# Two of 62 columns of a graph gather fetched row by row from SyncE and ScalarE

**Profile.** The page is one execution under the profiler, slowest core; times in us unless marked ns, Lnnn a source line. Parts: engine busy times, 40 slices in busy tenths (PEclk is TensorE's granted clock), DMA queues, the critical chain, the costliest instruction groups (busy, mean ns, idle before and its releaser), DMA issues.

```text
span 6175.7 us, 43265 instructions
## 1 busy us (share of the span) xinstructions
PE 717.5 (12%) x3385; PEld 432.8 (7%) x3385; DVE 2639.0 (43%) x5728; ACT 1484.5 (24%) x3620; POOL 4581.9 (74%) x4852
## 2 busy tenths in 40 slices
PE   1111111111100311111101110040000000000002
PEld 0000000000000200000000000030000000000002
DVE  5444444444444534333333433353333433334335
ACT  2111111111111322222222222222222222222222
POOL 5777777777776677777777777767777777777776
PEclk9999999999999655555555555575555555555556
DMA  4333333333333566666666666666666666666665
GB/s 133 108 105 108 108 105 108 106 108 108 105 106 101 161 216 213 214 215 211 216 211 216 213 213 211 209 192 212 216 213 214 214 212 216 212 215 214 210 211 165
DMA packets 377886, 1087.36 MB, mean 176 GB/s; under 512 B 94085, under 2 KB 146698, under 8 KB 377850
## 3 DMA queue, kind: packets, MB, share of 16 engines
q0 software_dynamic: 206720, 529.51, 30.7%
q1 hardware_dynamic: 147914, 537.81, 21.7%
q10 hardware_dynamic: 23216, 19.67, 1.2%
HBM read 554.47 MB, written 532.15 MB: 176 GB/s over the span
## 4 chain that ended last, share of the span: by engine, by line
POOL 72%; issue 24%; POOLq 1%; DMA 1%; DVE 1%; ACT 0%; PE 0%; SPq 0%; ACTq 0%; DVEq 0%
POOL ring L309 70%; POOL ring L340 2%; POOLq L306 1%; POOLq L303 0%; DVE agg L618 0%; ACT mm_ps L887 0%; DVE z_sum L625 0%; DMA ring<-features,index_stage 0%; DMA running_max_log<-ring 0%; PE mm_ps L774 0%; DMA ring<-running_max_log,end_row 0%; DMA ring<-x 0%; POOLq L317 0%; DVE stats L375 0%; DMA running_max_log<-patch,patch_row 0%
## 5 line engine op out<-in xcount | busy, mean ns | idle before, releaser
L309 POOL DMA_INDIRECT ring<-features,index_stage x4689 | 4433.6, 946 | 1492.3 <-issue 1455.5
L547 DVE SCALAR_TENSOR_TENSOR mm_ps<-back_ps,restart,ring 128x256 f32<-128x256 f32 (+1 forms) x783 | 350.5, 448 | 2888.3 <-DMA ring<-features,index_stage 2888.3
L832 ACT ACTIVATE ring<-back_ps 128x512 f32<-128x512 f32 (+1 forms) x780 | 410.0, 526 | 3587.3 <-DVE mm_ps L547 3587.3
L695 PE MATMUL mm_ps<-wr,h_turned 128*128 128x256 f32 (+1 forms) x500 | 224.9, 595 | 3004.3 <-ACT h_turned L851 3004.3
L832 ACT ACTIVATE ring<-carry_ps 128x512 f32<-128x512 f32 (+2 forms) x783 | 411.1, 525 | 508.1 <-DVE back_ps L547 508.1
L832 ACT ACTIVATE ring<-mm_ps 128x512 f32<-128x512 f32 (+1 forms) x783 | 411.6, 526 | 413.1 <-DVE carry_ps L547 413.1
L547 DVE SCALAR_TENSOR_TENSOR carry_ps<-mm_ps,restart,ring 128x256 f32<-128x256 f32 (+1 forms) x783 | 350.7, 448 | 113.6 <-DVE mm_ps L547 13.1
L547 DVE SCALAR_TENSOR_TENSOR back_ps<-carry_ps,restart,ring 128x256 f32<-128x256 f32 (+1 forms) x780 | 349.5, 448 | 111.9 <-DVE carry_ps L547 6.8
L547 DVE SCALAR_TENSOR_TENSOR mm_ps<-mm_ps,restart,ring 128x256 f32<-128x256 f32 (+1 forms) x783 | 350.7, 448 | 107.8 <-DVE mm_ps L547 7.0
L547 DVE SCALAR_TENSOR_TENSOR back_ps<-back_ps,restart,ring 128x256 f32<-128x256 f32 (+1 forms) x780 | 349.5, 448 | 110.5 <-DVE back_ps L547 6.9
L547 DVE SCALAR_TENSOR_TENSOR carry_ps<-carry_ps,restart,ring 128x256 f32<-128x256 f32 (+1 forms) x780 | 349.5, 448 | 107.4
(11 more groups left out here) (98 smaller groups left out, 670.2 us busy)
## 6 DMA issues: line engine op xcount, KB each, us to landing
running_max_log<-ring SPq DMA_DIRECT2D x520, 768.0 KB, 4.0
running_max_log<-ring SPq DMA_DIRECT2D x262, 384.0 KB, 2.4
ring<-features,index_stage POOLq DMA_INDIRECT x4689, 2.8
features<-h_out SPq DMA_DIRECT2D x50, 256.0 KB, 2.4
h_in<-features ACTq DMA_DIRECT2D x100, 128.0 KB, 2.2
ring<-x SPq DMA_DIRECT2D x5, 640.0 KB, 8.0
features<-ring SPq DMA_DIRECT2D x5, 640.0 KB, 4.0
h_in<-features ACTq DMA_DIRECT2D x50, 64.0 KB, 1.8
```

The lines of the kernel that those rows point to most:

```text
L309: pool.indirect_dma_start(ring[:, c * w:(c + 1) * w], None, tables[l], bass.IndirectOffsetOnAxis(ap=index_stage[:, b, u:u + 1].bitcast(U32 ...
L547: dve.scalar_tensor_tensor(out=slot(c), in0=slot(c - 1 if c else RING_COLS - 1), scalar=restart[:, bass.ds(i * RING_COLS + c, 1)], in1=rin ...
L695: pe.matmul(mm_ps[p][:, 0:n], h_turned[p][:, c, :], wr_sb[l][:, c, :], start=(c == 0), stop=False)
L832: nc.scalar.activation(ring[:, c * w:(c + wd) * w], scan_ps[j % BANKS][:, 0:wd * w], ACT.Copy).then_inc(lifted, 1)
```

**Timings so far.**

| what | value |
|---|---|
| time, median of 3 runs | 6177.24 us (6176.82 to 6177.59) |
| the profiled execution: time, span | 6177.4 us, 6175.7 us |
| GpSimd busy | 4581.9 us, 74% |
| VectorE busy | 2639.0 us, 43% |
| ScalarE busy | 1484.5 us, 24% |
| TensorE matmuls busy | 717.5 us, 12% |
| HBM read, written | 554.47 MB, 532.15 MB |

**Computes.**

```python
def _sage_conv(x, src, dst, Wl, bl, Wr):
    agg = jax.ops.segment_max(x[src], dst, num_segments=x.shape[0])
    agg = jnp.where(jnp.isfinite(agg), agg, 0.0)
    return agg @ Wl + bl + x @ Wr
...
    h = jax.nn.leaky_relu(_sage_conv(x, src, dst, Wl1, bl1, Wr1), NEG_SLOPE)
    h = jax.nn.leaky_relu(_sage_conv(h, src, dst, Wl2, bl2, Wr2), NEG_SLOPE)
    h = jax.nn.leaky_relu(_sage_conv(h, src, dst, Wl3, bl3, Wr3), NEG_SLOPE)
...
h = jnp.maximum(_layernorm(x, axis=-1), 0.0)
x = x + _L0_gnn_ref(h, edge_index, Wl1, bl1, Wr1, Wl2, bl2, Wr2, Wl3, bl3, Wr3)
```

**Modification.** The ring becomes 62 columns: 10 blocks of 6 that GpSimd gathers, and 2 columns (numbers 54 and 55 of a step) that are fetched by rows. A layer then takes 25 full steps and one of 13 columns without row columns. TensorE transposes the node numbers of the row columns, and a list of 128 numbers for each of them goes to DRAM. In each step SyncE fetches column 54 and ScalarE column 55: an engine loads 16 node numbers at a time from the list into registers, and issues for each a plain DMA of one row of the table into one partition of a buffer `row_in`. There is one such buffer for each engine. SyncE places its groups of 16 between its log writes, ScalarE between its copies for the nodes' own products. VectorE takes the two columns from `row_in` ahead of block 9. The running max is written in place in the ring, without PSUM and without ScalarE's `lift`; VectorE also stages the node numbers. The log of block 9 has 8 columns.

```diff
-BLOCKS = 9
+BLOCKS = 10
 BLOCK_COLS = 6
-RING_COLS = BLOCKS * BLOCK_COLS
+ROW_COLS = 2
+POOL_COLS = BLOCKS * BLOCK_COLS
+RING_COLS = POOL_COLS + ROW_COLS
+ROWS_AT = (BLOCKS - 1) * BLOCK_COLS
+ROW_REGS = 16
 TAIL_TILES = 10
 STORES = 5
-BANKS = 3
-STEP_PAIRS = RING_COLS // 2
-BLOCK_PAIRS = BLOCK_COLS // 2
-PRIMED = BANKS
+PRIMED = BLOCK_COLS + ROW_COLS
...
+    def first_col(b):
+        return b * BLOCK_COLS + (ROW_COLS if b == BLOCKS - 1 else 0)
+    def logged_cols(b, last):
+        return (ROWS_AT, BLOCK_COLS + ROW_COLS) if b == BLOCKS - 1 else (b * BLOCK_COLS, width(b, last))
...
-        scan_ps = [mm_ps[2], carry_ps, back_ps]
...
-            return body[:, bass.ds((step * BLOCKS + b) * (BLOCK_COLS * w), columns * w)]
+            return body[:, bass.ds(step * (RING_COLS * w) + c * w, columns * w)]
+        ROW_LISTS = STEPS
+        FULL_ROWS = P * DMA
+        def list_step(engine, e, step, l):
+            engine.dma_start(row_next[e][:, :], row_lists[bass.ds(step * ROW_COLS + e, 1), :]
+                             ).then_inc(row_list_loaded[e], DMA)
+        def fetch_rows(engine, regs, e, g, l):
+            w = shapes[l][0]
+            engine.load(regs, row_next[e][0:1, g * ROW_REGS:(g + 1) * ROW_REGS])
+            for k in range(ROW_REGS):
+                p = g * ROW_REGS + k
+                node = engine.snap(regs[k], min_val=0, max_val=NODES - 1)
+                engine.dma_start(row_in[e][p:p + 1, 0:w], tables[l][bass.ds(node, 1), :]
+                                 ).then_inc(rows_landed[l][e], DMA)
...
-                            pool.wait_ge(logged[b], i * DMA + LOGGED[b] * l)
+                            pool.wait_ge(logged[b], i * DMA + (LOGGED[b] * l + LOGGED_FROM[b]))
+                        if b == BLOCKS - 1:
+                            pool.wait_ge(logged[0], i * DMA + (LOGGED[0] * l + DMA))
                         pool.sem_inc(gathers_open, 1)
                         for u in range(width(b, last)):
-                            c = b * BLOCK_COLS + u
+                            c = first_col(b) + u
                             pool.indirect_dma_start(
                                 ring[:, c * w:(c + 1) * w], None, tables[l],
                                 bass.IndirectOffsetOnAxis(
...
+            dve.tensor_copy(row_cols[:, :].rearrange("p (s e) -> p s e", e=ROW_COLS),
+                            src_t[:, :].rearrange("p (s c) -> p s c", c=RING_COLS)[:, :, ROWS_AT:ROWS_AT + ROW_COLS]
+                            ).then_inc(row_cols_ready, 1)
...
+            dve.wait_ge(rows_turned, 1)
+            dve.tensor_copy(row_list[:, :], back_ps[0:STEPS * ROW_COLS, 0:P]).then_inc(row_list_made, 1)
...
-                    return scan_ps[c // 2 % BANKS][:, c % 2 * w:(c % 2 + 1) * w]
...
-                def scan_step(i, last):
+                def scan(i, c, rows):
+                    dve.wait_ge(scan_done, i * RING_COLS + (SCANS * l + PRIMED + c + 1))
+                    dve.scalar_tensor_tensor(
+                        out=slot(c), in0=slot(c - 1 if c else RING_COLS - 1),
+                        scalar=restart[:, bass.ds(i * RING_COLS + c, 1)],
+                        in1=rows, op0=ALU.add, op1=ALU.max).then_inc(scan_done, 1)
+                def stage(i, b):
+                    dve.tensor_copy(index_stage[:, b, :],
+                                    src_t[:, bass.ds(i * RING_COLS + (RING_COLS + first_col(b)), BLOCK_COLS)]
+                                    ).then_inc(index_staged, 1)
+                def scan_step(i, last, more):
                     for b in used_blocks(last):
                         if l == 0:
-                            make_hot(i, b, width(b, last))
+                            make_hot(i, b, last)
+                        if b == BLOCKS - 1:
+                            dve.wait_ge(logged[b], i * DMA + (LOGGED[b] * l + LOGGED_FROM[b]))
+                            for e in range(ROW_COLS):
+                                dve.wait_ge(rows_landed[l][e], i * FULL_ROWS + FULL_ROWS)
+                                scan(i, ROWS_AT + e, row_in[e][:, 0:w])
                         dve.wait_ge(landed[b], i * (DMA * BLOCK_COLS) + (LANDED[b] * l + DMA * width(b, last)))
+                        if more:
+                            stage(i, b)
                         for u in range(width(b, last)):
-                            c = b * BLOCK_COLS + u
-                            if c % 2 == 0:
-                                dve.wait_ge(lifted, i * STEP_PAIRS + (LIFTS * l + c // 2 + 1))
-                            dve.wait_ge(scan_done, i * RING_COLS + (SCANS * l + c + 1))
-                            dve.scalar_tensor_tensor(
-                                out=slot(c), in0=slot(c - 1 if c else RING_COLS - 1),
-                                scalar=restart[:, bass.ds(i * RING_COLS + c, 1)],
-                                in1=ring[:, c * w:(c + 1) * w], op0=ALU.add, op1=ALU.max).then_inc(scan_done, 1)
+                            scan(i, first_col(b) + u, slot(first_col(b) + u))
+                    if last and l < LAYERS - 1:
+                        for b in range(BLOCKS):
+                            dve.tensor_copy(index_stage[:, b, :],
+                                            src_t[:, first_col(b):first_col(b) + BLOCK_COLS]
+                                            ).then_inc(index_staged, 1)
...
-                def lift(i, b, last):
-                    for j in range(pairs_before(b, last), pairs_before(b + 1, last)):
-                        c, wd = 2 * j, min(2, LAST - 2 * j) if last else 2
-                        act.wait_ge(scan_done, i * RING_COLS + (SCANS * l + 1 + min(c + wd + 1, LAST if last else 1 << 20)))
-                        nc.scalar.activation(ring[:, c * w:(c + wd) * w], scan_ps[j % BANKS][:, 0:wd * w],
-                                             ACT.Copy).then_inc(lifted, 1)
-                def stage(i, b, last):
-                    if last:
-                        if l < LAYERS - 1:
-                            nc.scalar.activation(index_stage[:, b, :],
-                                                 src_t[:, b * BLOCK_COLS:(b + 1) * BLOCK_COLS],
-                                                 ACT.Copy).then_inc(index_staged, 1)
-                    else:
-                        nc.scalar.activation(
-                            index_stage[:, b, :],
-                            src_t[:, bass.ds(i * RING_COLS + (RING_COLS + b * BLOCK_COLS), BLOCK_COLS)],
-                            ACT.Copy).then_inc(index_staged, 1)
...
-                def lift_step(i, last, own_tiles, more):
-                    for b in used_blocks(last):
-                        lift(i, b, last)
-                        stage(i, b, last)
-                        if own_tiles and b in (0, 4):
-                            keep_turned(i, b // 4, more)
-                        elif own_tiles and b in (2, 6):
-                            keep_own(i, b // 4)
+                def rows_step(i, more):
+                    act.wait_ge(scan_done, i * RING_COLS + (SCANS * l + PRIMED + 1 - BLOCK_COLS))
+                    act.wait_ge(row_list_loaded[1], i * DMA + DMA * (ROW_LISTS * l + 1))
+                    act.sem_inc(rows_open, 1)
+                    for g in range(P // ROW_REGS):
+                        fetch_rows(act, regs, 1, g, l)
+                        if g in (1, 5):
+                            keep_turned(i, g // 4, more)
+                        elif g in (3, 7):
+                            keep_own(i, g // 4)
+                    list_step(act, 1, i + 1, l)
+                if l == 0:
+                    act.wait_ge(row_list_stored, DMA)
+                else:
+                    act.wait_ge(row_list_loaded[1], DMA * ROW_LISTS * l)
+                list_step(act, 1, 0, l)
                 load(0, 0)
                 load(1, 1)
-                with act.Fori(0, PAIRS - 1) as i:
-                    lift_step(i, False, True, True)
-                lift_step(PAIRS - 1, False, True, False)
-                if STEPS - 1 > PAIRS:
-                    with act.Fori(PAIRS, STEPS - 1) as i:
-                        lift_step(i, False, False, False)
-                lift_step(STEPS - 1, True, False, False)
+                with act.Fori(0, STEPS - 2) as i:
+                    rows_step(i, True)
+                rows_step(STEPS - 2, False)
...
-                def log_step(i, last):
-                    for b in used_blocks(last):
-                        c, columns = b * BLOCK_COLS, width(b, last)
-                        sp.wait_ge(lifted, i * STEP_PAIRS + (LIFTS * l + PRIMED + pairs_before(b + 1, last)))
-                        sp.dma_start(log_block(l, i, b, columns), ring[:, c * w:(c + columns) * w]
-                                     ).then_inc(logged[b], DMA)
+                def log(i, b, last):
+                    c, columns = logged_cols(b, last)
```

(102 more changed lines are left out.)

**Forecast.** The prediction took GpSimd to bound the gather loop, with 72% of the chain that ended last. 6177 us minus 188 for fewer gathers plus 6 for the smaller effects gave 5995 us, range 5965 to 6490, chance 0.57 for faster.

**Effect.** The edit cost 13.2% of the run time.

The changed kernel took 6992.54 us (median of 8, 6985.98 to 6996.46), the kernel before beside it 6177.07 us: a ratio of 1.1319, 95% interval 1.1307 to 1.1331. It is 815 us slower, where 182 us less had been forecast.

The account below looks back on a forecast made before the run.

Parts of the forecast that it names:

- the gathers: GpSimd's gather queue: 150 fewer gathers over three layers, at 1.256 us each, save 188 us, all on the path.
- the ring: Moving the running max to the ring and the staging to VectorE touches idle time only.
- the length of SyncE's pass: SyncE's loop: fetches, loads, log writes and end wait take 68 to 76 us, barely fitting GpSimd's 75.4 us step.
- log writes: SyncE's pass: ten log writes at about 0.37 us each.
- last row issued to last log issued: End of SyncE's pass: an estimated 8 us waiting for the last rows to land and for eight scans.
- The row term: SyncE's pass: 128 one-row DMAs, one starting every 0.37 us, cost some 48 us.
- The load term: SyncE's pass: eight register loads, by estimate 8 to 16 us, from one VectorE load in a 1.56 us gap.
- The way to the other side that was named: SyncE: 16-word load 3 us or more, or row fetch 0.5, makes passes 82 us, about 6490 us; slower's chance 0.38.

**Why the prediction was wrong.**

**The cause.** SyncE became the engine that sets the step. A pass of its loop took 83.0 us in the first layer, 91.8 in the second and 91.9 in the third; GpSimd needs 75.4 us for its 60 gathers. A block of the ring is free only when its log write has landed, and SyncE issues those writes between the row fetches; so GpSimd waits. In the trace 184 of its 327 pauses of over 0.8 us end 0.8 us behind the landing of a log write; for 458 of the 761 log writes no landing is recorded. The excess is 25 x 7.6 + 50 x 16.4 = 1010 us by these lengths. Without any row fetches the kernel took 5999.9 to 6019.2 us, and 6992.5 with them, so the measured excess is 973 to 993 us. With ScalarE's rows left out and SyncE's kept it took 6988 us, no less than with both; with SyncE's left out and ScalarE's kept it took 6175 us: it is SyncE's pass alone.

**Right: the gathers.** The prediction had 150 gathers fewer, at 1.256 us each, save 188 us. Without row fetches, and with everything else of the change in place, the time fell to 0.9719 of before (0.9702 to 0.9735), 175 us.

**Right: the ring.** The running max in SBUF and the staging on VectorE were said to touch idle time only. In the same run without row fetches a gather's median was 946 ns, as before.

**Wrong: the length of SyncE's pass.** This is the step that failed: the prediction had SyncE's row fetches, register loads, log writes and the wait at the end fit into a step of GpSimd. It added 68 to 76 us, which "barely fits" into 75.4. The second layer's pass, by the trace:

| term | predicted, us | measured, us |
|---|---|---|
| 128 rows: a register operation, a move, a DMA and the gaps between | 48 (0.37 each) | 53.5 (0.418 each) |
| 8 loads of 16 registers | 8 to 16 | 1.14 + 7 x 2.69 = 20.0 |
| log writes | 3.7, for all ten | 7 between the groups x 0.71 = 5.0 |
| last row issued to last log issued | 8 | 7.1, with the other three log writes |
| branch back to the first load | none | 5.2 |
| sum | 68 to 76 | 90.8 |

About 1 us of the 91.8 is not itemized here. No term alone makes the miss: the rows are 5.5 us over, the loads 4.0 us over the upper estimate, and the branch back, 5.2 us, was in no term. The row term came from a DMA alone, 0.37 us from start to start; the DMA instruction itself is shorter, 0.23 us for one row, but a register operation of 0.04, a move of 0.03 and three gaps of 0.03 to 0.05 us stand around it. The load term came from a single load of one value in a quiet phase. A load on its own does cost 1.14 us, but seven of eight here stand behind a log write: with the loads moved ahead of it their median fell from 2.7 to 1.2 us and the kernel from 6993 to 6663 us. The branch's 4.9 us without an instruction were left out without a reason; with four branches of five unrolled away the kernel took 6834 us.

**The way to the other side that was named** (6490 us, a pass of 82 us, if a load takes 3 us or a row 0.5 us) was the right mechanism, SyncE's pass over GpSimd's, but neither condition came true: 2.7 and 0.42 us. Two smaller overruns and the branch did it together, and made a longer pass than that. By the prediction's own terms either condition gives at least 48 + 24 + 3.7 + 8 = 83.7 us, so the end of its range was the least of that case and not its size. A range whose edge rests on one term going wrong was too narrow for a sum of several terms with a margin of nothing.

**How much the loads weigh.** With one load per step in place of eight, on both engines, the kernel took 6194 us, so the seven others cost 799 us. Of the parts of the pass that were changed one by one this is the greatest, though some of its time is waiting that moved: the last row of a pass then landed 1.9 to 6.1 us after issue instead of about 1.7, and the pass was 79.0 us where the plain difference gives 73.1. As that run fetches the same 16 rows again and again, its rows are not quite the kernel's.

Left open: whether rows can be fetched so that the gain of 175 us is kept. ScalarE's column alone gave 6175 us, with a pass of 79.4 us in the second layer, and the loads ahead of the log writes together with unrolling were not tried.

**What to carry to other kernels.**

When work goes to an engine that so far only issues DMAs, add up its whole pass, per item and per loop (register operations, moves, gaps, loads, the branch, the wait at the end), and compare it with the period of the engine that it relieves; a margin of a few per cent on estimates is none. Take prices from instructions that stand in the same company: a load behind a large DMA is another price than a load alone. And look for what else that engine does on the path: here it also issued the writes that free the buffers, so its delay reached the very engine that was to be relieved.

**What the runs showed of the hardware.**

- A register load that starts shortly behind a large DMA write is held up: on SyncE 16 numbers from SBUF took 1.14 us alone, 1.8 us right behind a 384 KB write and 2.7 us behind a 768 KB one. The other engine's loads are held up as well: in the changed kernel's second layer ScalarE's 49 loads that started within 1.5 us of SyncE's last log write took 2.7 us in the median, its 122 that started 2.5 us or more behind one took 1.3 us, though such a write takes 3.9 us to land. What the load waits for inside was not shown; the row DMAs behind a write took up to 1.3 us instead of 0.23 where no load stood between.
- Alone, a load is 1.14 us / 16 = 71 ns per register. The Trainium skill, "Runtime: NRT & Kernel Launch", section "Instruction fetch mechanics", gives about 200 ns per register; the loads that this page tells of come from HBM. For 16 numbers from SBUF the measured number decides.
- A loop whose body holds 128 row fetches stands still at each branch back: on SyncE 3.7 us in the first layer and 5.0 in the others, on ScalarE 2.5 to 2.9 us (medians by layer). SyncE's short loop in the kernel before took 0.12 us at its branch. With SyncE's rows alone, each of the 72 pauses holds one 8 KB packet of the queue that brings instructions, and the next instruction starts about 1.3 us behind its end. That queue had 825 packets with the rows of both engines, 415 with SyncE's alone and 23 without rows; unrolled, the gaps at the removed branches were gone. The same section of the Trainium skill says that a taken branch whose target is out of the window of fetched pages stalls until that page has come; the trace agrees, with one packet in each of the 72 pauses, which last 3.7 us in the first layer and 5.2 in the others (medians).
- Removing a stall can put the next instruction into another one: where a branch back was unrolled away, the load behind it took 3.25 us in place of 1.14.
